# A vision tower's attention: the causal mask of the score blocks as zeros written by Pool instead of a product of TensorE

## The chip, the cores and the metric

One core of a Trainium2 chip runs the whole kernel. The metric is the device time of one execution in microseconds (us). A core has five engines, each with its own queue of instructions in program order: TensorE (PE, matrix products into PSUM), VectorE (DVE), ScalarE (ACT), GpSimd (Pool; it doesn't touch PSUM here) and SyncE (SP, transfers). They meet only at semaphores: an instruction can raise one when it ends, and an engine can wait until one has reached a value.

## The reference

```python
h = tok(x)                            # x: (2, 1, 1024, 256)
h = h + attn(layernorm(h))
h = h + ffn(layernorm(h))             # 8 experts, two of them per token

# attn: 16 heads, content part 16 wide, rotary part 32 wide, over 1024 tokens, for 2 images
q = concat([q_content, q_rope]); k = concat([k_content, k_rope])
scores = einsum('bhqd,bhkd->bhqk', q, k) / sqrt(48)
scores = where(tril(ones(T, T)), scores, -inf)
attn = softmax(scores, axis=-1)
out = einsum('bhqk,bhkd->bhqd', attn, v)
```

The causal mask is what the change is about: a query attends to no key later than itself. Wherever a score has a key later than its query, its exponential must count as zero.

## The kernel before, in words

The program has three parts in a row: `prepare` (token weights, norms, low-rank projections, constants), `attention`, and `experts`. Only the first two are touched.

`attention` goes over 32 heads: 16 heads in G = 4 groups of J = 4, each group for two images (a "half" is one group of one image). The first three groups are one loop (`Fori`) on each engine, the last one is written out behind it, so its waits are on constants while those of the loop are on values computed in registers.

For each head the scores are computed twice. Once in the orientation queries x keys, only to take each query's maximum (`maximum` on TensorE, line 521, and its reduction on VectorE, line 761): twelve chunks X0 to X11 of up to 512 keys. The maxima are turned (`turn_maxima`, event M) and put into two extra rows of the operand `qa`, so that the second computation, keys x queries (`score`, line 550, events S), comes out with the maximum subtracted. `steps()` lists its twelve steps: `c` is a chunk of 512 queries, `kt` a tile of 128 keys, and `lo` the column from which queries of the chunk aren't all ahead of the keys. For c = 0 the four steps 0 to 3 hold a diagonal block of 128 x 128, at columns `lo` to `lo + P`; for c = 1 these are steps 8 to 11. In such a block, half the pairs have to go.

`score` writes two products, `kst` times `qa` and times `qb` (high and low parts), into one of two PSUM banks `sc`. In a diagonal step a third product follows (line 564): the identity in bfloat16 times `mask_kq`, a constant tile with -2^100 in the masked triangle, adds that to the block. ScalarE's `exponential` (line 664) waits for `score_ps` and writes `prob[:, u, lo:W]` in float32, with `exp_done`. `values` (line 567, events V0 to V3) multiplies `prob` with the values into `acc`: V0 takes steps 0 to 2, V1 3 and 4, V2 5 to 8, V3 9 to 11, and waits for `exp_done` of each step.

The maxima have a mask of their own, `mask_qk` (line 538), which stays. The chunk X needs `max_taken` of the chunk two before it, since there are two PSUM banks for it.

The order of all this is written out by hand in `slot` (line 395), and every engine picks its own events out of it:

```python
    order = """S2 S3 V0 X0 S4 T1 X1 L1 X2 S5 P0 X3 S6 V1 S7 X4 X5 P1 S8 X6 X7 S9 X8 X9
               P2 S10 X10 X11 S11 V2 U0 M0 V3 K0 N0 N1 O0"""
```

X, T, M and L belong to the next head; N0 and N1 are the scores' steps 0 and 1 of the next head; U and K (transposes and operands) belong to the head after it; P is a projection for the next half (at most three a head: `TILES` gives 3, 3, 2, 0 for the four heads of a half, and the last half has none); O turns the output. Where one pass of this order is meant, the text says slot.

Pool has two tasks in it. On T and K it makes a second copy of the queries (`second_queries`, line 711): it waits for ScalarE's copy (`qa_ready`) and adds a zero column `nothing` to 48 x 512 elements. On P it does the rotary arithmetic of one tile of tokens (`arrange`, line 476: five products and sums). Everything in Pool's queue is done in this order.

Of the kernel before, what the change touches and what calls it, by code (L numbers as in the profile page):

```python
# [18 lines left out]
ALU = mybir.AluOpType  # L19
# [3 lines left out]
P = 128  # L23
# [5 lines left out]
HD = CON + ROPE  # L29
# [6 lines left out]
ROWS = LOW + HD  # L36
TOKH = 128
W = 512
# [42 lines left out]
def prepare(nc, d, k):  # L81

    with ExitStack() as ctx:
# [54 lines left out]
        with nc.Block() as block:  # L138
# [28 lines left out]
            @block.gpsimd  # L167
            def _(pool):
                step = Chain(pool, pool_step)
                step.did(pool.memset(k["ident"][:], 0.0))  # L170
                step.did(pool.memset(mask1[:], 0.0))
                step.did(pool.memset(mask2[:], 0.0))
                step.did(pool.memset(lowrow[:], -1.0))
                step.settle()
                step.did(pool.affine_select(out=k["ident"][:], in_=k["ident"][:], compare_op=ALU.not_equal, fill=1.0,
                                            base=0, pattern=[[-1, P]], channel_multiplier=1))

                step.did(pool.affine_select(out=mask1[:], in_=mask1[:], compare_op=ALU.is_ge, fill=-BIG,
                                            base=0, pattern=[[-1, P]], channel_multiplier=1))
                step.did(pool.affine_select(out=mask2[:], in_=mask2[:], compare_op=ALU.is_ge, fill=-BIG,  # L180
                                            base=0, pattern=[[1, P]], channel_multiplier=-1))
                step.did(pool.memset(lowrow[0:KVR, :], 0.0))
                step.settle()
                pool.tensor_copy(k["ident_b"][:], k["ident"][:])
                pool.tensor_copy(k["mask_qk"][:], mask1[:])
                pool.tensor_copy(k["mask_kq"][:], mask2[:]).then_inc(const_ready, 1)

                for n in range(POOL_WEIGHTS, NW):
                    tiles = slice(4 * n, 4 * n + 4)
                    pool.wait_ge(x_in[n], 16)  # L190
                    pool.wait_ge(wt_ready, 1)
                    pool.tensor_tensor(k["h"][:, tiles, :], xin[:, tiles, :],
                                       wt[:, tiles].rearrange("p (t a) -> p t a", a=1).to_broadcast([P, 4, D]),
                                       ALU.mult).then_inc(h_weighted, 1)

                step.did(pool.memset(k["vst"][:], 0.0))
                step.settle()
                step.did(pool.memset(k["vst"][:, :, :, :, CON:CON + 1], 1.0))
                step.settle()
# [184 lines left out]
CH = list(chunks())  # L384
ST = list(steps())
NC, NS = len(CH), len(ST)
EARLY = [x for x in range(NC) if CH[x][0] < 4]
LATE = [x for x in range(NC) if CH[x][0] >= 4]
RAWS = BT
# [37 lines left out]
def attention(nc, k):  # L427
# [3 lines left out]
    with ExitStack() as ctx:  # L431
        def sb(name, shape, dt=F32):
            return ctx.enter_context(nc.sbuf_tensor(name, shape, dt))

        def sem(name):
            return ctx.enter_context(nc.semaphore(name))
# [11 lines left out]
        osb = sb("osb", [P, 2 * P])  # L448
        rcp = sb("rcp", [P, BT])
        nothing = sb("nothing", [HD, 1])  # L450
        kst, qa, qb = k["kst"], k["qa"], k["qb"]
        xn, qc, kv, vst, att = (k[n] for n in ("xn", "qc", "kv", "vst", "att"))
        ident, ident_b, mask_qk, mask_kq = (k[n] for n in ("ident", "ident_b", "mask_qk", "mask_kq"))
# [6 lines left out]

        (proj_done, raw_ready, arr_ready, qk_turned, khi_ready, klo_ready, qa_ready, qa2_ready, qb_ready, max_ps, max_taken,
         mcol_ready, m_turned, mrow_ready, mrow2_ready, score_ps, exp_done, av_done, o_taken, o_turned, att_ready,
         pool_step, dve_step, o_step, arr_step, first_arr, pads_ready, pad_step) = (sem(n) for n in (
             "proj_done", "raw_ready", "arr_ready", "qk_turned", "khi_ready", "klo_ready", "qa_ready", "qa2_ready", "qb_ready",
             "max_ps", "max_taken", "mcol_ready", "m_turned", "mrow_ready", "mrow2_ready", "score_ps", "exp_done", "av_done",
             "o_taken", "o_turned", "att_ready", "at_pool_step", "at_dve_step", "o_step", "arr_step", "first_arr", "pads_ready", "pad_step"))

        def next_half(g, b):

# [22 lines left out]
        with nc.Block() as block:  # L492
            @block.tensor
            def _(pe):
# [55 lines left out]
                def score(hd, r, u):  # L550
                    c, kt, lo = ST[u]
                    if kt == 0:
                        pe.wait_ge((mrow_ready, mrow2_ready)[c], 1 + hd + 1)
                    if not (isinstance(hd, int) and hd * NS + u < 2):
                        pe.wait_ge(exp_done, 1 + hd * NS + (u - 1))
                    left = min(lo, W - FULL)
                    q = slice(c * W + left, (c + 1) * W)
                    key = slice(kt * P, (kt + 1) * P)
                    out = sc[u % 2]
                    diagonal = kt >= 4 * c  # L560
                    pe.matmul(out[:, left:W], kst[:, r, key], qa[:, r, q], start=True, stop=False)  # L561
                    last = pe.matmul(out[:, left:W], kst[0:ROWS, r, key], qb[:, r, q], start=False, stop=not diagonal)  # L562
                    if diagonal:
                        last = pe.matmul(out[:, lo:lo + P], ident_b[:], mask_kq[:], start=False, stop=True)  # L564
                    last.then_inc(score_ps, 1)

                def values(hd, j, b, v):

                    if v == 0:
                        pe.wait_ge(o_taken, 1 + hd)  # L570
                    for u in range(*VALUES[v]):
                        c, kt, lo = ST[u]
                        pe.wait_ge(exp_done, 1 + hd * NS + (u + 1))
                        for i in range(lo // P, 4):
                            last = pe.matmul(acc[32 * i:32 * i + 32, c * P:(c + 1) * P], vst[:, b, kt, j, :],  # L575
                                             prob[:, u, i * P:(i + 1) * P], start=(kt == 0), stop=(kt == 4 * c + i))
                    last.then_inc(av_done, 1)
# [126 lines left out]
            @block.gpsimd  # L704
            def _(pool):

                for i, pad in enumerate((kst[HD - CON:LOW], qa[HD - CON:LOW], qb[0:LOW])):
                    pool.memset(pad.bitcast(F32), 0.0).then_inc(pad_step, 1)
                    pool.wait_ge(pad_step, i + 1)
                pool.memset(qk[:].rearrange("p b t j s x -> p (b t j) (s x)")[:, :, HD:LOW], 0.0).then_inc(pads_ready, 1)  # L710
                def second_queries(hd, r, hh):

                    cols = slice(hh * W, (hh + 1) * W)
                    pool.wait_ge(qa_ready, hd * 2 + (hh + 1))
                    pool.wait_ge(qa2_ready, 1 + hd * 2 + hh)

                    pool.tensor_tensor(qa[LOW:ROWS, r, cols], qa[0:HD, r, cols].bitcast(F32),  # L717
                                       nothing[:].to_broadcast([HD, W]), ALU.add).then_inc(qa2_ready, 1)

                def group(g, last):  # L720
                    for hd, half, j, b, events in slots(g, last):

                        arranged = half * BT + (0 if last and b == B - 1 else TILES[j][0])
                        copied = hd * 2 + 3
                        for what, i in events:
                            if what == "P":
                                arranged = arranged + 1
                                pool.wait_ge(qa2_ready, 1 + copied)
                                arrange(pool, pool_step, half * BT + i, half + 1, 1 - b, i, arr_ready)
                            elif what == "T":  # L730
                                copied = copied + 1
                                pool.wait_ge(arr_ready, 1 + arranged)
                                second_queries(hd + 1, (j + 1) % 2, i)
                            elif what == "K":
                                copied = copied + 1
                                pool.wait_ge(arr_ready, 1 + arranged)
                                second_queries(hd + 2, j % 2, i)

                head_start(pool, arr_ready, qa2_ready)
                pool.wait_ge(pads_ready, 2)  # L740
                for hh in range(2):
                    second_queries(0, 0, hh)
                second_queries(1, 1, 0)
                pool.wait_ge(qa2_ready, 4)
                pool.wait_ge(first_arr, BT)
                with pool.Fori(0, G - 1) as g:
                    group(g, False)
                group(G - 1, True)

            @block.vector  # L750
# [595 lines left out]
```

## Time and profile before

| | us |
|---|---|
| median of three runs | 1048.36 |
| the runs | 1046.74, 1049.66, 1048.36 |
| the profiled execution, its own time | 1046.74 |
| its span | 1046.7 |
| TensorE busy | 974.6 |
| VectorE busy | 581.1 |
| ScalarE busy | 447.6 |
| Pool busy | 257.9 |

The span is the time from the first to the last instruction. TensorE's busy time counts a product from its start to its modelled end, and successive products overlap, so the sum says more about occupancy than about what is gained when one goes. The attention runs from about 87 to 728 us of the span.

### The profile page before, as it was taken

How to read it: one execution, taken by the hardware profiler on the slowest of the kernel's cores; microseconds unless marked ns; L12 is line 12 of the kernel's file. 1: busy time of each engine (PE TensorE's matmuls, PEld its weight loads, DVE VectorE, ACT ScalarE, POOL GpSimd, SP SyncE). 2: the span in 40 equal slices, each digit the busy share in tenths (PEclk: the TensorE clock that was granted, in tenths of full speed). 3: DMA queues.
4: the chain of work that ended last, by engine and by line, in shares of the span. 5: the costliest groups of instructions: out<-in, count | busy, mean ns of one | idle time of the engine just before them, and what ended most of it. 6: DMA issues, size and time to landing. Idle time of an engine off the chain costs nothing. (4 is left out here: it accounts for less than half of the span.)

```text
span 1046.7 us, 22239 instructions
## 1 busy us (share of the span) xinstructions
PE 974.6 (93%) x7302; PEld 755.6 (72%) x7302; DVE 581.1 (56%) x1253; ACT 447.6 (43%) x1014; POOL 257.9 (25%) x396
## 2 busy tenths in 40 slices
PE   5576999999899999899999999999887999999998
PEld 2454777777677777677777777776656888888887
DVE  2656456556455556455655565662857455545445
ACT  2232554554455455345455455454342333333232
POOL 2021342342343333243343243010311101111010
PEclk9586999999899999899999999999978999999999
DMA  8000000000000000000000000000101001010002
GB/s 229 1 1 0 2 2 2 2 2 1 5 2 2 2 3 1 4 2 2 2 2 2 2 1 1 2 2 15 59 1 61 1 1 61 1 58 2 0 0 80
DMA packets 16345, 16.09 MB, mean 15 GB/s; under 512 B 5488, under 2 KB 12912, under 8 KB 16240
## 3 DMA queue, kind: packets, MB, share of 16 engines
q1 hardware_dynamic: 16240, 14.69, 4.6%
q8 instruction: 65, 1.06, 0.4%
q14 instruction: 40, 0.33, 0.1%
HBM read 12.59 MB, written 2.10 MB: 14 GB/s over the span
## 5 line engine op out<-in xcount | busy, mean ns | idle before, releaser
L764 DVE TENSOR_REDUCE pmax<-mxp 128x1 f32<-128x512 f32 (+3 forms) x384 | 200.4, 555 | 205.3 <-PE mxp L536 119.5
L672 ACT ACTIVATE prob<-sc 128x512 f32<-128x512 f32 (+3 forms) x384 | 186.0, 493 | 186.1 <-PE sc L564 101.8
L561 PE MATMUL sc<-qa,kst 114*128 114x512 f32 (+2 forms) x384 | 169.9, 442 | 9.0 <-issue 6.5
L535 PE MATMUL mxp<-kst,qa 112*128 112x512 f32 (+2 forms) x384 | 158.1, 412 | 7.7 <-DVE qb L758 3.4
L717 POOL TENSOR_TENSOR qa<-qa,nothing 48x512 fp32r<-48x512 f32 x64 | 66.3, 1036 | 349.7 <-ACT qa L658 339.5
L562 PE MATMUL sc<-qb,kst 112*128 112x512 f32 (+2 forms) x384 | 135.0, 351 | 0.0
L536 PE MATMUL mxp<-kst,qb 112*128 112x512 f32 (+2 forms) x384 | 133.8, 355 | 0.0
L575 PE MATMUL acc<-prob,vst 128*32 128x128 f32 x2304 | 110.0, 279 | 0.0
L1085 ACT ACTIVATE sg<-pc 128x512 f32<-128x512 f32 x64 | 38.1, 597 | 167.3 <-PE pc L72 167.3
L1163 DVE TENSOR_TENSOR hm<-sg,pc 128x512 f32<-128x512 f32 x64 | 43.9, 688 | 117.5 <-ACT sg L1085 117.5
L535 PEld LDWEIGHTS mxp<-kst,qa 112*128 112x128 f32 x384 | 75.2, 196 | 36.3 <-issue 15.1
L70 PE MATMUL pc<-yh,guh 128*128 128x512 f32 x256 | 101.0, 395 | 0.0
L71 PE MATMUL pc<-yl,guh 128*128 128x512 f32 x256 | 100.7, 393 | 0.0
L72 PE MATMUL pc<-yh,gul 128*128 128x512 f32 x256 | 100.3, 392 | 0.0
L561 PEld LDWEIGHTS sc<-qa,kst 114*128 114x128 f32 x384 | 76.0, 198 | 30.3 <-issue 19.7
L575 PEld LDWEIGHTS acc<-prob,vst 128*32 128x32 f32 x2304 | 75.6, 109 | 22.7 <-issue 14.3
L70 PE MATMUL pc<-dnh,hmh 128*128 128x256 f32 x256 | 73.4, 287 | 6.5 <-DVE h L1173 6.5
L536 PEld LDWEIGHTS mxp<-kst,qb 112*128 112x128 f32 x384 | 75.3, 196 | 5.5
L562 PEld LDWEIGHTS sc<-qb,kst 112*128 112x128 f32 x384 | 74.4, 194 | 0.1
L71 PE MATMUL pc<-dnl,hmh 128*128 128x256 f32 x256 | 73.2, 286 | 0.0
L72 PE MATMUL pc<-dnh,hml 128*128 128x256 f32 x256 | 73.1, 286 | 0.0
L923 POOL TENSOR_TENSOR gul<-gu,guh 128x1024 fp32r<-128x1024 f32 x8 | 19.1, 2385 | 219.0 <-ACT dnh L1062 219.0
(187 smaller groups left out, 1698.2 us busy)
## 6 DMA issues: line engine op xcount, KB each, us to landing
gu<-in_guT SPq DMA_DIRECT2D x8, 512.0 KB, 4.9
xT<-in_xT SPq DMA_DIRECT2D x4, 512.0 KB, 6.8
xin<-in_x SPq DMA_DIRECT2D x4, 512.0 KB, 9.6
dn<-in_dnT SPq DMA_DIRECT2D x8, 256.0 KB, 5.7
out_h<-h SPq DMA_DIRECT2D x4, 512.0 KB, 2.9
wkr<-in_W_krope SPq DMA_DIRECT2D x1, 512.0 KB, 5.8
wqx<-in_W_qrope SPq DMA_DIRECT2D x1, 256.0 KB, 6.1
wo<-in_W_o SPq DMA_DIRECT2D x1, 256.0 KB, 2.8
```

Source lines behind the costliest of these rows:

```text
L70: pe.matmul(out, sh, mh, start=first, stop=False)
L71: pe.matmul(out, sh, ml, start=False, stop=False)
L72: return pe.matmul(out, sl, mh, start=False, stop=last)
L535: pe.matmul(out[:, 0:full], qa[0:ROWS, r, q], keys, start=True, stop=False)
L536: last = pe.matmul(out[:, 0:full], qb[:, r, q], keys, start=False, stop=not diagonal)
L561: pe.matmul(out[:, left:W], kst[:, r, key], qa[:, r, q], start=True, stop=False)
L562: last = pe.matmul(out[:, left:W], kst[0:ROWS, r, key], qb[:, r, q], start=False, stop=not diagonal)
L575: last = pe.matmul(acc[32 * i:32 * i + 32, c * P:(c + 1) * P], vst[:, b, kt, j, :], prob[:, u, i * P:(i + 1) * P], start=(kt == 0), stop=( ...
L672: act.activation(prob[:, u, lo:W], sc[u % 2][:, lo:W], ACT.Exp, scale=SCALE).then_inc(exp_done, 1)
L717: pool.tensor_tensor(qa[LOW:ROWS, r, cols], qa[0:HD, r, cols].bitcast(F32), nothing[:].to_broadcast([HD, W]), ALU.add).then_inc(qa2_ready, 1)
L764: dve.tensor_reduce(k["pmax"][:, ck, t:t + 1], mxp[x % 2][:, 0:w], AX.X, ALU.max).then_inc(max_taken, 1)
L1163: dve.tensor_tensor(hm[:, r, fc, :], sg[:, r, fc, :], ps[2 * fc + 1][:], ALU.mult).then_inc(hm_ready, 1)
```

## The change

The mask product of the score blocks goes. Instead, once ScalarE has written a diagonal step's exponentials, Pool writes zeros over the masked triangle of its 128 x 128 block in `prob` (`affine_select`, in place), and `values` waits for that as well. `mask_kq`, its copy in `prepare` (line 186) goes; `const_ready` is raised by the copy ahead of it.

```diff
+DIAGONAL = [u for u in range(NS) if ST[u][1] >= 4 * ST[u][0]]
...
+        tick = sb("tick", [HD, 1])
...
-                    diagonal = kt >= 4 * c
                     pe.matmul(out[:, left:W], kst[:, r, key], qa[:, r, q], start=True, stop=False)
-                    last = pe.matmul(out[:, left:W], kst[0:ROWS, r, key], qb[:, r, q], start=False, stop=not diagonal)
-                    if diagonal:
-                        last = pe.matmul(out[:, lo:lo + P], ident_b[:], mask_kq[:], start=False, stop=True)
-                    last.then_inc(score_ps, 1)
+                    pe.matmul(out[:, left:W], kst[0:ROWS, r, key], qb[:, r, q], start=False, stop=True).then_inc(score_ps, 1)
...
                         pe.wait_ge(exp_done, 1 + hd * NS + (u + 1))
+                        if u in DIAGONAL:
+                            pe.wait_ge(cut_done, hd * len(DIAGONAL) + (DIAGONAL.index(u) + 1))
...
                                        nothing[:].to_broadcast([HD, W]), ALU.add).then_inc(qa2_ready, 1)
+                    pool.wait_ge(qa2_ready, 1 + hd * 2 + (hh + 1))
+
+                def cut(hd, u):
+
+                    if u in DIAGONAL:
+                        block = prob[:, u, ST[u][2]:ST[u][2] + P]
+                        pool.wait_ge(exp_done, 1 + hd * NS + (u + 1))
+                        pool.tensor_tensor(tick[:], nothing[:], nothing[:], ALU.add)
+                        pool.affine_select(out=block, in_=block, compare_op=ALU.is_ge, fill=0.0, base=0,
+                                           pattern=[[1, P]], channel_multiplier=-1).then_inc(cut_done, 1)
+                        pool.wait_ge(cut_done, hd * len(DIAGONAL) + (DIAGONAL.index(u) + 1))
...
                         for what, i in events:
-                            if what == "P":
+                            if what == "S":
+                                cut(hd, i)
+                            elif what == "N":
+                                cut(hd + 1, i)
+                            elif what == "P":
...
+                for u in range(2):
+                    cut(0, u)
                 with pool.Fori(0, G - 1) as g:
```

There are eight cuts a head, 256 in all, at the place of each diagonal S or N in Pool's order.

## Rows read from the trace of the kernel before

**Rows 1.** page: busy times per engine; granted clock of the 40 slices

```profile
PE 974.6 (93%) x7302; PEld 755.6 (72%) x7302; DVE 581.1 (56%) x1253; ACT 447.6 (43%) x1014; POOL 257.9 (25%) x396
...
PEclk9586999999899999899999999999978999999999
```

**Rows 2.** TensorE's groups: busy us, mean ns | idle before

```profile
L564 PE MATMUL sc<-mask_kq,ident_b 128*128 128x128 bf16 x256 | 59.4, 232 | 0.0
```

**Rows 3.** TensorE's timeline, slot without projections: start us, us, instruction

```profile
408.39 0.39 PE L561 MATMUL sc<-qa,kst 114*128 114x256 f32 x1
...
409.28 0.86 PE L575 MATMUL acc<-prob,vst 128*32 128x128 f32 x18
...
409.75 0.39 PE L575 MATMUL acc<-prob,vst 128*32 128x128 f32 x4
410.07 0.38 PE L535 MATMUL mxp<-kst,qa 112*128 112x256 f32 x1
...
417.85 0.23 PE L564 MATMUL sc<-mask_kq,ident_b 128*128 128x128 bf16 x1
418.01 0.50 PE L535 MATMUL mxp<-kst,qa 112*128 112x512 f32 x1
```

**Rows 4.** timeline of ScalarE, the same slot

```profile
406.88 0.59 ACT L658 ACTIVATE qa<-prep 48x512 fp32r<-48x512 f32 x1
...
409.12 0.38 ACT L672 ACTIVATE prob<-sc 128x256 f32<-128x256 f32 x1 [0.40 <-PE sc L564]
```

**Rows 5.** timeline of VectorE, the same slot, the reduction of X6

```profile
417.26 0.69 DVE L764 TENSOR_REDUCE pmax<-mxp 128x1 f32<-128x512 f32 x1 [0.62 <-PE mxp L536]
```

**Rows 6.** timeline of TensorE, a slot with projections, without and behind a mask

```profile
355.83 0.40 PE L562 MATMUL sc<-qb,kst 112*128 112x512 f32 x1
356.06 0.40 PE L535 MATMUL mxp<-kst,qa 112*128 112x512 f32 x1
356.29 0.39 PE L536 MATMUL mxp<-kst,qb 112*128 112x512 f32 x1
...
358.36 0.23 PE L564 MATMUL sc<-mask_kq,ident_b 128*128 128x128 bf16 x1
358.40 0.47 PE L535 MATMUL mxp<-kst,qa 112*128 112x512 f32 x1
358.71 0.40 PE L536 MATMUL mxp<-kst,qb 112*128 112x512 f32 x1
```

**Rows 7.** timeline of Pool, the kernel's start

```profile
1.16 0.10 POOL L173 MEMSET lowrow<- 128x1 f32 x1
1.51 0.29 POOL L175 TENSOR_SCALAR_AFFINE_SELECT ident<-ident 128x128 f32<-128x128 f32 x1 [0.24 <-POOL lowrow L173]
```

**Rows 8.** timeline of Pool, around the slot of rows 3

```profile
400.33 0.88 POOL L485 TENSOR_TENSOR ros<-raw,sin 128x128 f32<-128x128 f32 x2
401.29 0.46 POOL L488 TENSOR_TENSOR qk<-roc,ros 128x128 f32<-128x128 f32 x1
...
407.67 1.03 POOL L717 TENSOR_TENSOR qa<-qa,nothing 48x512 fp32r<-48x512 f32 x1 [5.52 <-ACT qa L658]
```

**Rows 9.** timelines of Pool and of TensorE, before the first head

```profile
92.23 1.03 POOL L717 TENSOR_TENSOR qa<-qa,nothing 48x512 fp32r<-48x512 f32 x1 [6.55 <-ACT qa L658]
...
93.37 0.77 PE L535 MATMUL mxp<-kst,qa 112*128 112x512 f32 x1 [2.45 <-POOL qa L717]
```

**Rows 10.** timelines of TensorE and Pool, slots with P2: V3, P2's last add

```profile
345.94 0.85 PE L575 MATMUL acc<-prob,vst 128*32 128x128 f32 x12
...
365.36 0.45 POOL L489 TENSOR_TENSOR qk<-roc,ros 128x128 f32<-128x128 f32 x1
...
366.28 0.85 PE L575 MATMUL acc<-prob,vst 128*32 128x128 f32 x12
```

**Rows 11.** timeline of TensorE behind the branch of the loop

```profile
429.46 0.58 PE L561 MATMUL sc<-qa,kst 114*128 114x256 f32 x1 [3.56 <-issue]
...
430.98 1.51 PE L575 MATMUL acc<-prob,vst 128*32 128x128 f32 x18
```

More of the change, by code:

```diff
@@ L184, in _ @@
                 pool.tensor_copy(k["ident_b"][:], k["ident"][:])
-                pool.tensor_copy(k["mask_qk"][:], mask1[:])
-                pool.tensor_copy(k["mask_kq"][:], mask2[:]).then_inc(const_ready, 1)
+                pool.tensor_copy(k["mask_qk"][:], mask1[:]).then_inc(const_ready, 1)
                 for n in range(POOL_WEIGHTS, NW):
@@ L462, in attention @@
          mcol_ready, m_turned, mrow_ready, mrow2_ready, score_ps, exp_done, av_done, o_taken, o_turned, att_ready,
-         pool_step, dve_step, o_step, arr_step, first_arr, pads_ready, pad_step) = (sem(n) for n in (
+         pool_step, dve_step, o_step, arr_step, first_arr, pads_ready, pad_step, cut_done) = (sem(n) for n in (
              "proj_done", "raw_ready", "arr_ready", "qk_turned", "khi_ready", "klo_ready", "qa_ready", "qa2_ready", "qb_ready",
              "max_ps", "max_taken", "mcol_ready", "m_turned", "mrow_ready", "mrow2_ready", "score_ps", "exp_done", "av_done",
-             "o_taken", "o_turned", "att_ready", "at_pool_step", "at_dve_step", "o_step", "arr_step", "first_arr", "pads_ready", "pad_step"))
+             "o_taken", "o_turned", "att_ready", "at_pool_step", "at_dve_step", "o_step", "arr_step", "first_arr", "pads_ready", "pad_step", "cut_done"))
         def next_half(g, b):
```

## The prediction

> **What bounds the kernel now.** I read the page's busy times and its slices first, then TensorE's list of instruction groups, then the timeline of one head of the attention, one engine after the other. TensorE is busy 93% of the span, Pool 25% [rows 1]. The 256 mask products that go cost 59.4 us of "busy" [rows 2], but products overlap, so this is not what they are worth: what counts is when the next one starts. The attention holds 32 heads (16 heads, 2 images), each one pass of the hand-written order ("slot" below). A slot with the next half's projections takes 20.3 us (V3 at 345.94 to the next at 366.28) [rows 10]. The slot's events on TensorE are in order, so any event that starts late pushes all later ones, unless a later wait is longer anyway.
>
> Two stretches of a slot matter. In the first, S2, S3, V0, X0 run at 408.39 (S2), 409.28 (V0), 410.07 (X0) [rows 3]. V0 multiplies the exponentials of steps 0, 1 and 2, and step 2's exponential is only two events old: ScalarE does it from 409.12 to 409.50 [rows 4], and TensorE takes it at 409.75 [rows 3]. So the time between an exponential and its use is at its shortest here. In the second, X4 to X11 with S8 to S11 between them, the maxima of VectorE set the pace in slots without projections: the reduction of X6 starts at 417.26 and takes 0.69, and X8, which needs its bank, starts at 418.01, 0.06 after; the mask product ahead of X8 starts at 417.85, 0.16 before it, though without a wait the next product starts 0.04 after a mask [rows 3, 5, 6].
>
> **What the removal gives.** In the order L562, L535, L536 at 512 columns without a mask the starts are 0.23 and 0.23 apart (355.83, 356.06, 356.29). Behind a mask they are 0.04 (358.36 to 358.40) and then 0.31 (358.40 to 358.71) [rows 6]: the short mask doesn't cover the next weight load, so a mask that nothing else hides costs 0.04 + 0.31 - 0.23 = 0.12, not its 0.05 of columns. If every one of 256 were worth that, the gain would be 31 us. But:
> - S0, S1, S2, S3 (four a head): they stand ahead of V0, and V0's end is set by the cut (below), so they give nothing of their own.
> - S8: worth 0.12 where a projection (P1) lies between X5 and S8, so that X6 isn't waiting for VectorE: 21 slots (7 halves, three slots each). In the other 11 X6 waits for VectorE as X8 does, zero.
> - S9: zero everywhere, X8 waits for VectorE's reduction.
> - S10: 0.12 in the 14 slots with P2 ahead of it, zero in 18.
> - S11: V2 stands behind it. I take 0.07, between the 0.04 of the start behind a mask and the full 0.12, in all 32.
>
> Sum: 21 x 0.12 + 14 x 0.12 + 32 x 0.07 = 2.5 + 1.7 + 2.2 = 6.4 us. Bounds: 4 (S11 at zero) to 8 (at 0.12).
>
> **What the cuts cost.** A cut is four things in Pool's queue: the wait for the exponential, the small add into `tick` (48x1), the select on 128x128, and a wait for its own end before the next. The select takes 0.29 (the first at the start, 128x128 float32) [rows 7]; this is the same operation and shape, so I take it. The tick has no row: the one-element memset is 0.10; from below that is its bound; from above, an add of 128 elements takes 0.46 and one of 512 takes 1.03, which drawn back to one element leaves 0.27 [rows 7, 8]. I take 0.15, as the memset is nearest in size. The wait for itself: Pool's add at 401.29 starts 0.08 after the product it waits for ended (400.33 + 0.88) [rows 8]; the queries' copy, with three waits against registers in front of it, starts 0.20 after ScalarE's end (406.88 + 0.59 to 407.67) [rows 4, 8]; the first select after a wait, at the start, began 0.25 after its release (1.16 + 0.10 to 1.51) [rows 7]. I take 0.14. One cut thus repeats every p = 0.14 + 0.15 + 0.29 = 0.58, with ends 0.08 + 0.10 + 0.29 = 0.47 and 0.20 + 0.27 + 0.29 = 0.76.
> [...]
>
> Where do they stand in Pool's queue? Behind K0's `second_queries`, which runs 407.67 to 408.70 [rows 8], come cut 0 and cut 1 (N0, N1), then cut 2 and cut 3. Exponential 0 is done before that, so Pool starts at 408.70 and is the bound for the whole train: cut 2 ends at 408.70 + 3p = 410.44. Its input (409.50 in the profile, some 0.07 earlier in the new kernel) is there before cut 2 starts, at 409.86. From Pool's end to TensorE's start a wait took 0.11 (92.23 + 1.03 to 93.37) [rows 9]: step 2's products start at 410.55 instead of 409.75, and X0, 0.32 behind them, at 410.87 instead of 410.07 [rows 3]. So V0 delays each slot by 3p - 0.94 = 0.80, with ends 0.47 and 1.34. Nothing later absorbs it: X0 to X4 follow one another on TensorE, and the VectorE loop starts from X4. K0's place is fixed by the transposes of the maxima (M0) through ScalarE, and TensorE's path from M0 to X0 is also unchanged, so the delay is per slot and new in each.
>
> This holds in 28 slots. Not in the two behind the loop's branch, where TensorE waits 3.56 for its own jump and Pool has long cut 0 and 1; there V0 starts at 430.98 at half clock and even step 2 is cut in time [rows 11]; nor in the first and the last head, where no `second_queries` stands in front. Of the 28, 7 lie in the last, unrolled group, whose waits are on constants: there I take p = 0.48 and a delay of 0.5.
> Sum: 21 x 0.80 + 7 x 0.5 = 20.3 us.
>
> **The other new waits.** V1 needs cut 3 (ends 411.0, V1 starts some 3 us later): hidden. V2 needs cut 8, V3 cuts 9 to 11. In the 14 slots with P2, Pool's `arrange` of P2 ends at 365.36 + 0.45 = 365.81, and cuts 10 and 11 queue behind it: 365.81 + 2p = 366.97, against V3's start at 366.28 and its last products some 0.4 later [rows 10]. So V3 ends about 0.3 later there. But K0 doesn't move with it (ScalarE hands over K0's queries by M0), and V0 is held by K0's end plus three cuts, so V3's stall falls into the wait that V0 has anyway: cost zero, and 14 x 0.3 = 4 if that cover fails. The `arrange` of P0 and P1, the second `second_queries` (T1) and Pool's other customers have one to several us to spare. The added wait behind `second_queries` stands before a wait that comes later. The mask copy in `prepare` is 0.3 us at the start, and TensorE waits long for other things: zero.
>
> **Sum.** +20.3 - 6.4 = +13.9 us. The profiled execution's own time is 1046.74, its span 1046.7; the median of the three runs, 1048.36, lies 1.6 above, and the change adds to either alike. On the median: 1062.3. With p at 0.47 everywhere: 28 x 0.47 - 6.4 = +6.8, 1055. With p at 0.76 (0.6 in the last group, delay 0.86): 21 x 1.34 + 6 - 6.4 = +27.7, 1076.
>
> **Rivals.**
> - *Pool keeps up* (faster). If successive cuts overlap and wake at once, so that 3p is under 0.94, thus p under 0.31, V0 isn't held; X0 even moves up by about 0.15 for the masks of S2 and S3: -6.4 - 28 x 0.15 = -10.6, 1038. For it: two adds of 0.46 in a row take 0.88, so Pool begins one before the last is done [rows 8]. Against: those have no wait between them, each cut waits for its own end, and the select's own 0.29 leaves nothing for the rest. Chance 0.05.
> - *Both meet* at p about 0.39: delay 0.23, 28 x 0.23 = 6.4, no change, 1048. It needs a tick and a wait of 0.10 together. Chance 0.06.
> - *A dearer select*: on live data, with PE and ScalarE on the same tiles, 0.46 as for Pool's adds of that size [rows 8]: p = 0.75 or more, and with the select's set-up again each time (0.25 instead of 0.14) 0.86: delay 1.64, 28 x 1.64 - 6.4 = +39.5, 1088. Against: the adds read two operands. Chance 0.10.
> - *The clock.* Rows: after a gap of 3.56 the 18 products of V0 take 1.51 at the half clock (1.2 GHz) instead of 0.86 at 2.4 [rows 3, 11]. If a stall of 0.8 in each slot had the same effect for V0 alone, it would add 28 x 0.65 = 18: 1080, and more if longer. Against: the waits here are well under the ones after which this trace shows the lower clock, and the slices show 8 or 9 tenths through all waits of the attention but the jumps [rows 1]. Chance 0.02. The Trainium skill (TensorE: Matmul & The Clock Gate, A second HAM failure mode: psum-queue depth-cycling) says that frequent micro-idles between groups of products alone can bring the clock down; this trace shows no such case in its waits under 1 us.
>
> **How the numbers follow.** My forecast, Pool's train holding V0, has 0.77: 1055 to 1076 with 1062 in it. A measurement of this kernel can't tell less than 0.3% (3.1 us) from no change. Faster takes the first rival, 0.05; same the second and a little of the forecast's lower end, 0.07; slower the rest, 0.88. Range 1053 to 1077: below it lie the two first rivals, above it most of the dearer select.
>
> **What would show it.** In the new trace V0's products come in three bunches, the last 0.11 after a select of Pool, and the list of TensorE's waits names Pool for L575 (the values), 28 times about 0.5 to 0.9 and some 14 at V3. Select to select in a train from N0 to S3: 0.58 apart (0.47 to 0.76), with select 0.29 and tick 0.10 to 0.27. Slots without projections grow by some 0.7, with P0 to P2 by some 0.5. X6 to X8 stays at 1.5. Wrong would be: V0 without a wait for Pool (then the first rival), V0 waiting for cut 0 for longer than the train explains, a select over 0.4, or half clock within a slot.

## The result, and the profile after

The changed kernel takes 1073.91 us (median; 1072.92 to 1075.71), the kernel before 1048.81 in the same comparison: ratio 1.0249, 95% interval 1.023 to 1.0269. It is slower by 25.1 us. The forecast was slower, 1062.3, with a range of 1053 to 1077: the sign and the place are right, the time is in the range, and the size is almost twice the 13.9 us of the sum. Times are medians.

The page of the changed kernel, its busy times and the granted clock of the slices:

```profile
PE 978.0 (91%) x7046; PEld 744.9 (69%) x7046; DVE 585.5 (55%) x1253; ACT 447.4 (42%) x1014; POOL 365.2 (34%) x907
...
PEclk9676899999899999899999999999988999999999
```

The groups of instructions on Pool (busy us, mean ns | idle before, releasers):

```profile
L726 POOL TENSOR_SCALAR_AFFINE_SELECT prob<-prob 128x128 f32<-128x128 f32 x256 | 73.0, 285 | 0.0
L725 POOL TENSOR_TENSOR tick<-nothing 48x1 f32<-48x1 f32 x256 | 47.8, 187 | 112.1 <-ACT prob L671 82.9 <-POOL prob L726 21.4 <-POOL qa L716 4.7
```

Against [rows 1], TensorE's busy time has gone up by 3.4 us though 256 products are gone (x7302 to x7046), and Pool's by 107. The 59.4 us of [rows 2] are nowhere to be seen in the time.

Head 15 of the changed kernel, the one that [rows 3, 4, 8] show of before. Pool first (start us, us, instruction [idle <-releaser]):

```profile
424.07 1.04 POOL L716 TENSOR_TENSOR qa<-qa,nothing 48x512 fp32r<-48x512 f32 x1 [2.75 <-ACT qa L657]
425.31 0.19 POOL L725 TENSOR_TENSOR tick<-nothing 48x1 f32<-48x1 f32 x1 [0.20 <-POOL qa L716]
425.45 0.28 POOL L726 TENSOR_SCALAR_AFFINE_SELECT prob<-prob 128x128 f32<-128x128 f32 x1
425.95 0.19 POOL L725 TENSOR_TENSOR tick<-nothing 48x1 f32<-48x1 f32 x1 [0.21 <-ACT prob L671]
...
426.58 0.19 POOL L725 TENSOR_TENSOR tick<-nothing 48x1 f32<-48x1 f32 x1 [0.21 <-POOL prob L726]
426.72 0.28 POOL L726 TENSOR_SCALAR_AFFINE_SELECT prob<-prob 128x128 f32<-128x128 f32 x1
```

TensorE in the same stretch:

```profile
425.79 0.43 PE L574 MATMUL acc<-prob,vst 128*32 128x128 f32 x8 [0.19 <-ACT prob L671]
426.43 0.42 PE L574 MATMUL acc<-prob,vst 128*32 128x128 f32 x6 [0.21 <-POOL prob L726]
427.06 0.41 PE L574 MATMUL acc<-prob,vst 128*32 128x128 f32 x4 [0.21 <-POOL prob L726]
427.57 0.38 PE L536 MATMUL mxp<-kst,qa 112*128 112x256 f32 x1
```

The queries' copy ends at 425.11, and three cuts follow it, 0.63 apart from tick to tick (425.31, 425.95, 426.58). V0, before one run of 18 products from 409.28, stands in three bunches of 8, 6 and 4, each right behind the end of a select (cut 0 ends at 425.73 and the first bunch starts at 425.79, cut 2 ends at 427.00 and the last bunch starts at 427.06). Two of these rows name ScalarE as the releaser, as its exponential of step 2 ended at about the same time; but neither cut 1 nor V0's first step needs that one, both need the end of cut 0. X0 stands 0.51 behind the last bunch, not 0.32 as in [rows 3].

The list of TensorE's waits puts 8.1 us down to Pool for the values, in 40 waits of at most 0.3 each. The forecast had 28 of 0.5 to 0.9: the delay is spread over three short waits a head, and part of it lies under products that are still ending.

One other thing does not show in that head. Three stretches of the same trace (us from and to, length, TensorE's busy time and instructions, granted clock, then the DMA share and GB/s):

```profile
176.60:180.00 3.40, 3.40 (x14) 0.51 0.02 5
180.10:197.00 16.90, 15.85 (x136) 1.00 0.01 1
197.10:200.50 3.40, 3.40 (x16) 0.50 0.00 0
```

TensorE's timeline at the first of them:

```profile
175.91 0.41 PE L574 MATMUL acc<-prob,vst 128*32 128x128 f32 x4 [0.20 <-POOL prob L726]
...
177.15 0.78 PE L561 MATMUL sc<-qa,kst 114*128 114x512 f32 x1
...
180.25 0.48 PE L561 MATMUL sc<-qa,kst 114*128 114x512 f32 x1
```

Directly behind V0's waits in heads 3 and 4, the clock is halved for a short stretch: a product of 512 columns takes 0.78 at half clock and 0.48 at the full one. In the kernel before, the attention is at the full clock in one piece between the loop's jumps:

```profile
110.00:268.00 158.00, 154.39 (x1360) 1.00 0.01 2
276.00:428.00 152.00, 149.28 (x1315) 1.00 0.01 2
437.00:710.00 273.00, 271.31 (x2384) 1.00 0.01 2
```

From the starts of products in both traces, the 24.7 us that the 30 heads 1 to 30 take longer (from the maxima's transposes M to the next head's) fall on three parts of the order:

```
us longer than before                M to X0    X0 to X4    X4 to next M
21 heads of the loop                  +22.9       +3.4         -4.3
2 heads at the loop's jumps            +0.8       -2.3         -0.7
7 heads of the last group              +5.9       +0.1         -0.9
```

M to X0 has the delay of V0 by Pool's cuts (called the hold from here on), X0 to X4 the stretches at half clock (+1.6 each in heads 3 and 4), X4 to M the gain of S8 to S11. Of the rest of the profiled execution's 27.3 us, +3.0 lies before head 1 and -0.4 behind head 30. Before head 1 the clock changes several times in every execution; a second execution of the same kernel stood at -1.1 there.

### The profile page after: what moved, and what is told of

Same layout as the page of the kernel before. It is cut to its first block and busy times, and to the rows that moved or that the text cites. A ratio compares the mean times of both kernels' runs of the same rounds, so it can differ in the third digit from the quotient of the medians.

```text
span 1074.0 us, 22991 instructions
## 1 busy us (share of the span) xinstructions
PE 978.0 (91%) x7046; PEld 744.9 (69%) x7046; DVE 585.5 (55%) x1253; ACT 447.4 (42%) x1014; POOL 365.2 (34%) x907
## 3 DMA queue, kind: packets, MB, share of 16 engines
q8 instruction: 63, 1.03, 0.4%
## 5 line engine op out<-in xcount | busy, mean ns | idle before, releaser
L574 PE MATMUL acc<-prob,vst 128*32 128x128 f32 x2304 | 125.5, 282 | 14.7 <-POOL prob L726 8.1
L562 PE MATMUL sc<-qb,kst 112*128 112x512 f32 (+2 forms) x384 | 136.2, 355 | 0.0
L574 PEld LDWEIGHTS acc<-prob,vst 128*32 128x32 f32 x2304 | 71.6, 110 | 62.5 <-POOL prob L726 28.5
L725 POOL TENSOR_TENSOR tick<-nothing 48x1 f32<-48x1 f32 x256 | 47.8, 187 | 112.1 <-ACT prob L671 82.9
L562 PEld LDWEIGHTS sc<-qb,kst 112*128 112x128 f32 x384 | 75.2, 196 | 1.6
```

Source lines behind the costliest of these rows:

```text
L725: pool.tensor_tensor(tick[:], nothing[:], nothing[:], ALU.add)
```

## The experiments

Each kernel stands beside runs of the kernel before on the same chip (their medians are 1047.6 to 1049.4), and its ratio is to these. Where a head is given, it is from the starts in the trace, and heads are counted from 0.

**No cuts at all**: what the removal alone is worth.

```diff
-                        if u in DIAGONAL:
-                            pe.wait_ge(cut_done, hd * len(DIAGONAL) + (DIAGONAL.index(u) + 1))
...
-                    pool.wait_ge(qa2_ready, 1 + hd * 2 + (hh + 1))
...
-                    if u in DIAGONAL:
+                    if False:
```

> The mask products of the score blocks are gone and no cut is made at all (the scores' causal mask is left out, so the diagonal blocks' later keys keep their exponentials); Pool and the values have no new wait. My theory: a mask is worth what the following product gains: 6.4 us from S8, S10, S11, and 0.15 us a head from N0 to X0, 4.8 us; together -11 us, so 1037 to 1038. Rival a (every mask worth 0.12 us): -31, 1018. Rival b (TensorE isn't the bound, masks worth nothing): 1048.

1031.52, ratio 0.9858 (0.9818 to 0.9898): -16.6, some 6 us more than expected. In the trace, heads 1 to 30 save 13.6: 4.4 between X4 and M and 3.4 between M and X0 in the 21 loop heads (0.2 of it is lost from X0 to X4), 1.6 in the last seven, and 4.5 at the two jumps, where the stretch at half clock is half as long (3.4 and not 6.8 us each). Another 1.2 lies before head 1 and 2.9 behind head 30, where the change touches only the last head. So per head the theory's prices hold (0.36 a loop head), rival a would have given 0.96 and is out, and what comes on top lies at the jumps and outside the heads, which no step of mine priced.

**Both masks**: the cost of the cuts alone.

```diff
+                pool.tensor_copy(k["mask_kq"][:], mask2[:]).then_inc(const_ready, 1)
...
+                    diagonal = kt >= 4 * c
...
+                    if diagonal:
+                        last = pe.matmul(out[:, lo:lo + P], ident_b[:], mask_kq[:], start=False, stop=True)
```

> The mask products stay as in the kernel before, and Pool makes its cuts as well. My theory: from the maxima's transposes to X0 a head takes 1.0 to 1.07 us longer in the 21 loop heads and 0.8 in 7 others, held by Pool's train of cuts, and nothing is gained: +28 us and up to 4 from stretches at the lower clock, 1076 to 1081, thus 3 to 7 us above the changed kernel. Rival (it is the missing products that hurt, by a lower clock or otherwise): below the changed kernel's 1074.

1075.78, ratio 1.0256 (1.0209 to 1.0303): +27.7. M to X0 is 23.4 longer in the loop heads and 6.0 in the last seven, as in the changed kernel, although every mask product is there. So the cuts cost 28 to 29 us (27.7 by the medians, 29.4 by the sum of M to X0), and the missing products are not the harm. It lies only 1.9 above the changed kernel, under the expected 3 to 7, and the runs of the two kernels overlap (1071.05 to 1078.78 against 1072.92 to 1075.71). What the removal gives shows in the trace: X4 to M is 0.1 us shorter than before over the 21 loop heads, against 4.3 in the changed kernel.

V0 of one head of this kernel, TensorE:

```profile
342.72 0.43 PE L579 MATMUL acc<-prob,vst 128*32 128x128 f32 x8
343.34 0.42 PE L579 MATMUL acc<-prob,vst 128*32 128x128 f32 x6 [0.20 <-POOL prob L731]
343.97 0.41 PE L579 MATMUL acc<-prob,vst 128*32 128x128 f32 x4 [0.20 <-POOL prob L731]
```

The bunches are again 0.63 apart.

**V0 later**, with the cuts, and as a control in the kernel before:

```diff
-    order = """S2 S3 V0 X0 S4 T1 X1 L1 X2 S5 P0 X3 S6 V1 S7 X4 X5 P1 S8 X6 X7 S9 X8 X9
+    order = """S2 S3 X0 S4 T1 V0 X1 L1 X2 S5 P0 X3 S6 V1 S7 X4 X5 P1 S8 X6 X7 S9 X8 X9
```

> The changed kernel with V0 behind X0, S4 and T1 in TensorE's order instead of ahead of them; all engines read the same order, only TensorE's changes by it. My theory: V0 reaches step 2 after the cut is there, so the hold of V0 goes in every head, and what is left is the gain of 11 us less the wait of V3 for cuts 10 and 11 in 14 heads, 0.3 us each, which the hold covered before: -6.5, about 1042, range 1038 to 1046. Rival (the cost lies in contention or in TensorE's doubled waits): it stays over 1060.

> The kernel before with V0 behind X0, S4 and T1, as a control. My theory: V0 isn't held by anything there, so the place makes no difference: 1048.8 within 3. Rival (the new order is better by itself and would explain a gain of the kernel with cuts): under 1044.

With cuts 1046.52, ratio 0.9982 (0.9961 to 1.0002), 27 below the changed kernel: the hold is gone, and the list of TensorE's waits no longer names Pool for the values. It is 4.5 above the expected 1042 and 0.5 outside the range. The control is 1053.09, ratio 1.0049 (1.0024 to 1.0074), 5 above before, just outside what I expected: the new place itself costs some 0.2 a loop head and 0.07 in the last group; why is not shown. So the 1046.5 is what the changed mask makes of an order that is worse by itself: 6.6 less than its control, as the theory has it. But the traces divide this otherwise. Heads 1 to 30 take 6.9 less than in the control, of which only 1.6 lie in the 21 loop heads, 0.8 in the last seven, and 4.4 at the two jumps, where the half clock lasts 3.4 and not 6.8 us each, as in the kernel without cuts.

**A second tick** in each cut: each cut of the train is longer by 0.14.

```diff
-                        pool.tensor_tensor(tick[:], nothing[:], nothing[:], ALU.add)
+                        pool.tensor_tensor(tick[:, 0:1], nothing[:], nothing[:], ALU.add)
+                        pool.tensor_tensor(tick[:, 1:2], nothing[:], nothing[:], ALU.add)
```

> The changed kernel with a second small add in each cut (48x1, into a column of its own). My theory, Pool's train of cuts behind K0's copy holds V0: each cut repeats 0.14 us later, V0's third part comes 0.42 us later in 28 heads, +11.8 us, 1084 to 1088. Rival (the hold is the way from the exponential through the wait, or TensorE's own doubled waits, and Pool's queue has room): at most 0.14 us a head, 1074 to 1078.

1103.32, ratio 1.0537 (1.0489 to 1.0585). Theory and rival were both wrong on the time: +29 over the changed kernel, not +12. The train does what the theory says. Pool in one head:

```profile
437.04 0.19 POOL L725 TENSOR_TENSOR tick<-nothing 48x1 f32<-48x1 f32 x1 [0.20 <-POOL qa L716]
...
437.82 0.19 POOL L725 TENSOR_TENSOR tick<-nothing 48x1 f32<-48x1 f32 x1 [0.21 <-ACT prob L671]
```

TensorE in the same head:

```profile
437.66 0.43 PE L574 MATMUL acc<-prob,vst 128*32 128x128 f32 x8 [0.34 <-POOL prob L727]
438.44 0.42 PE L574 MATMUL acc<-prob,vst 128*32 128x128 f32 x6 [0.35 <-POOL prob L727]
439.22 0.41 PE L574 MATMUL acc<-prob,vst 128*32 128x128 f32 x4 [0.36 <-POOL prob L727]
```

Ticks and bunches stand 0.78 apart, and heads whose clock stays up are 0.4 to 0.7 longer than in the changed kernel. M to X0 is longer by 13.8 us over the 28 heads, near the 11.8 of the theory. But in ten of the heads X0 to X4 is 1.3 to 1.6 longer than before as well, and there the clock is halved behind V0, which adds 11.4 us over what the changed kernel has of it. Three of these ten stretches:

```profile
353.30:356.70 3.40, 3.40 (x17) 0.50 0.02 5
373.70:377.10 3.40, 3.34 (x17) 0.51 0.01 2
527.30:530.70 3.40, 3.40 (x15) 0.51 0.02 5
```

**The gaps filled**: the same kernel with products that nobody needs, in V0's waits.

```diff
+                        if v == 0 and u in (1, 2):
+                            for _ in range(2):
+                                pe.matmul(acc[0:32, 2 * P:4 * P], vst[:, b, 0, j, :], prob[:, 0, 2 * P:4 * P], start=True, stop=True)
```

> As two_ticks, with four products more in V0 whose result nobody reads: two of 256 columns ahead of the wait for step 1 and two ahead of step 2, where TensorE stands idle for Pool. The trace of two_ticks shows ten stretches of 3.41 us at half the clock inside the attention beside those at the loop's jumps, the changed kernel's shows two. Theory: the waits for Pool leave TensorE so little to do that its clock is halved now and then; with the gaps filled these stretches go, at most 3 are left, and the time falls from 1103 to 1086 to 1093, though there is more work. Rival (these stretches come by themselves, or from something else): ten again, 1103 or more.

1090.90, ratio 1.0399 (1.0359 to 1.0439): 12.4 faster than without the extra products, as the theory had it. None of the ten stretches is left (stretches of TensorE, granted clock behind the busy time):

```profile
140.00:278.00 138.00, 133.40 (x1126) 1.00 0.01 2
290.00:449.00 159.00, 153.99 (x1301) 1.00 0.01 2
460.00:700.00 240.00, 232.42 (x1949) 1.00 0.01 2
```

Head 4, which took 23.0 us with two ticks, now takes 21.6. That shows the cause: waits well under 1 us (0.34 to 0.36), three in a row, made the clock fall, and work in them keeps it up.

**The tick alone**, the select left out of each cut:

```diff
-                        pool.tensor_tensor(tick[:], nothing[:], nothing[:], ALU.add)
-                        pool.affine_select(out=block, in_=block, ...).then_inc(cut_done, 1)
+                        pool.tensor_tensor(tick[:], nothing[:], nothing[:], ALU.add).then_inc(cut_done, 1)
```

> The changed kernel with the select left out of each cut (the scores' mask is left out by it); the small add raises cut_done, and all waits of the values stay. Theory, the length of Pool's train: each cut repeats 0.28 us earlier, step 2 is ready 0.8 us earlier, V0 is held by 0.1 to 0.4 us instead of 1.05, no stretch at the lower clock: 1035 to 1043. Rival (TensorE's doubled waits or the hand-over cost the time, whatever Pool does between): over 1055.

1050.46, ratio 1.0010 (0.9988 to 1.0031): between theory and rival, in the range of neither. Ticks stand 0.39 apart, as Pool's timeline shows:

```profile
411.48 0.19 POOL L725 TENSOR_TENSOR tick<-nothing 48x1 f32<-48x1 f32 x1 [0.20 <-POOL qa L716]
411.87 0.19 POOL L725 TENSOR_TENSOR tick<-nothing 48x1 f32<-48x1 f32 x1 [0.20 <-POOL tick L725]
412.26 0.19 POOL L725 TENSOR_TENSOR tick<-nothing 48x1 f32<-48x1 f32 x1 [0.20 <-ACT prob L671]
```

TensorE in the same head has V0 in one piece:

```profile
411.73 1.18 PE L574 MATMUL acc<-prob,vst 128*32 128x128 f32 x18
413.02 0.38 PE L536 MATMUL mxp<-kst,qa 112*128 112x256 f32 x1
```

M to X0 is 5.43 in this head (15), against 5.06 before, 4.91 without cuts and 6.16 in the changed kernel: against no cuts the hold is 0.5, where I had expected at most 0.4. No stretch at half clock lies in the heads but at the jumps. Over the 1031.5 of no cuts, M to X0 adds 10.9 us in the 21 loop heads and 2.1 in the last seven, which gives 1044.5; some 4 us of the 6 that are left lie before the first head in the trace (its S2 at 110.8 against 106.4), and 1.8 at the jumps. Of the 1.25 us a head that cuts add to M to X0 over no cuts, the select is 0.73, about six tenths; the rest is waiting and tick.

**K0 behind cuts 0 and 1** in Pool's order:

```diff
+                        events = [e for e in events if e[0] != "K"] + [e for e in events if e[0] == "K"]
```

> The changed kernel with Pool's copy of the queries (K0) behind cuts 0 and 1 instead of ahead of them. Theory: cuts 0 and 1 come earlier, but each only behind its exponential, and K0's 1.03 us then stand between cut 1 and cut 2; step 2's cut ends about 0.75 us later, 28 heads: +21 us by itself, and more stretches at half clock, 5 to 12 of them at 1.5 to 2 us: 1095 to 1120. Rival (the sum of Pool's work counts, not its order): 1074.

1133.00, ratio 1.0787 (1.0752 to 1.0822): the direction and the mechanism as expected, the time 13 us above the expected range. One head, TensorE:

```profile
454.90 0.71 PE L574 MATMUL acc<-prob,vst 128*32 128x128 f32 x14
457.29 0.41 PE L574 MATMUL acc<-prob,vst 128*32 128x128 f32 x4 [1.68 <-POOL prob L726]
```

Steps 0 and 1 go in one run now, and step 2 waits 1.68 for the cut that stands behind K0's copy. M to X0 is 1.05 longer than in the changed kernel (44.8 against 22.9 over the 21 heads, both against before), where 0.75 was expected, and in 19 heads X0 to X4 is 1.3 to 2.8 longer than before, at half clock, where 5 to 12 were expected: over the changed kernel 22 + 5 from the place (loop and last group) and 29 from the clock. The same work of Pool in another order, 59 us slower.

**The changed kernel again**, for a second trace.

> The changed kernel once more, unchanged, for a second trace. If the two stretches at half clock inside the attention belong to the kernel, a few (0 to 4) are there again, at other heads; the hold of V0 is 1.05 us in each head as before; 1071 to 1076.

1071.58 in its one run. M to X0 is 22.5 longer in the loop heads; one stretch at half clock is there (172.50 to 175.90, granted clock 0.50), in head 3, which had one in the first trace too, and not at another head as I had expected. So the hold is the same in both executions, and the stretches are few and not always as many.

**V0 and V1 joined** at V1's place: the kernel before, the changed one, and the changed one with Pool's P2 behind cut 11.

```diff
-VALUES = ((0, 3), (3, 5), (5, 9), (9, NS))
+VALUES = ((0, 5), (5, 9), (9, NS))
-    order = """S2 S3 V0 X0 S4 T1 X1 L1 X2 S5 P0 X3 S6 V1 S7 X4 X5 P1 S8 X6 X7 S9 X8 X9
-               P2 S10 X10 X11 S11 V2 U0 M0 V3 K0 N0 N1 O0"""
+    order = """S2 S3 X0 S4 T1 X1 L1 X2 S5 P0 X3 S6 V0 S7 X4 X5 P1 S8 X6 X7 S9 X8 X9
+               P2 S10 X10 X11 S11 V1 U0 M0 V2 K0 N0 N1 O0"""
...
+                        third = [e for e in events if e[0] == "P"][2:]      # in Pool's order, the third kernel alone
+                        events = [e for e in events if e not in third]
+                        at = events.index(("S", NS - 1)) + 1
+                        events = events[:at] + third + events[at:]
```

> The kernel before with V0 and V1 joined into one event at V1's place (steps 0 to 4 together), so that values are taken in three parts instead of four. My theory: one changeover of TensorE less, 0.15 to 0.25 us a head as the late V0 cost about 0.2 more: -5 to -8 us, 1040 to 1043. Rival (no effect of changeovers): 1048.

> The changed kernel with V0 and V1 joined at V1's place. My theory: cut 2 has 3 us more, the hold of V0 is gone; what remains is the removal's gain (1031.5 without cuts), the joined values' -5 to -8, and the last values' wait for cuts 10 and 11 in 14 heads, +4: 1027 to 1032. Rival (cuts disturb in other ways too): over 1040.

> As three_v, and Pool does the rotary work of P2 behind cut 11 instead of ahead of cut 10. My theory: the wait of the last values goes too, 14 x 0.3 = 4 us less than three_v. Rival: the arranged rows come too late for the turns (T of the fourth head, U of the third), then as three_v or slower.

Before with joined values: 1043.97, ratio 0.9962 (0.9942 to 0.9983), -3.6: 0.1 a head in the loop, less than expected. Changed with joined values: 1035.12, ratio 0.9891 (0.9850 to 0.9932), 3 above the expected range and well under the rival's 1040. With P2 behind: 1033.65, ratio 0.9876 (0.9836 to 0.9917). So the change of mask, which costs 25 us in the given order, gains about 9 in this one (1043.97 to 1035.12), and the last kernel is the fastest of all that mask the scores. In the traces of these two, heads 1 to 30 differ by 5.5 us, and 2.6 of these lie at the jumps, where one stretch at half clock is 3.4 and not 6.8 us long. The last values' wait went from M to N0 as expected (2.07 with it, 1.75 without, in the heads with P2), and M to X0 in these heads from 4.52 to 4.21. So the 0.3 a head are real, and heads 1 to 30 take 4.2 us less; but the medians differ by 1.5 and not 4, less than the runs of either kernel scatter (2.4 us each), so the 4 us are not shown in the whole time. The busy line of the last kernel:

```profile
PE 950.3 (92%) x7046; PEld 748.1 (73%) x7046; DVE 583.3 (57%) x1253; ACT 447.9 (43%) x1014; POOL 366.5 (36%) x907
```

Pool is as busy as in the changed kernel (366.5 to 365.2), and the list of TensorE's waits doesn't name its cuts: they cost little or nothing here. (This order with no cuts at all was not measured.)

## Why the prediction was right or wrong

**What bounds, and where the change bites: right.** V0 behind Pool's train of cuts behind K0's copy, in three bunches; nothing between X0 and X4 absorbs it. The late V0 and the joined values take the cost away, the kernel with both masks keeps it.

**The hold of V0: the mechanism right, the term too small.** 20.3 us were summed, 28.8 measured (22.9 + 5.9). Per loop head 0.80 became 1.09 on average (1.07 in the second trace). The tick-to-tick distance was 0.63 and not 0.58: +0.16 for three cuts, from the wait for its own end (0.20 to 0.21 and not 0.14; the rival row, the copy behind three waits, was the nearer one), while the tick stood 0.14 and the select 0.285 as taken. The hand-over to TensorE took 0.06 and not the 0.11 of [rows 9]: -0.05. And the term that I left out: behind a bunch of values that begins after a wait, X0 starts 0.51 later, not the 0.32 that hold inside a flowing run: +0.19. In the last group the ticks are 0.51 apart and the hold 0.8, where p = 0.48 and 0.5 were taken: there too.

The trace also shows where the 0.51 comes from. X0 has four waits in front of it (lines 524 to 528), and in the loop TensorE's sequencer computes a threshold for each (register instructions of 0.06 to 0.07 us). In head 15 these start at 427.06, 427.19, 427.33 and 427.46, the first together with the last bunch, as the sequencer can't run ahead of V0's own wait; X0 starts at 427.57, behind the fourth. In the kernel before they start at 409.56 to 409.96, beginning ahead of the four products of step 2 (409.75), so less of them is left behind those. In the last group, where the thresholds are constants, X0 starts 0.34 behind the last four products (710.48 to 710.82). No run changes these waits alone, so this is read from the traces and not tested.

**That the time lies inside the range is in part luck.** The range was wide for the sake of p (up to 0.76), which was measured as 0.63. The longer p accounts for some 3 of the 11 us between the sum and the measured change; the restart of X0 (0.19 in each of 21 heads, 4 us) and the clock (3 us) stood in no term, and the room made for p held them. The forecast had also named half clock within a slot as a sign of being wrong.

**What the removal gives: right, in the sum and in its parts.** 6.4 us were summed for S8 to S11, 6.0 measured between X4 and M in the 30 heads. In loop heads with P2, S8 gave 0.13, S9 nothing, S10 0.12 and S11 0.08, where 0.12, 0, 0.12 and 0.07 were taken. [Rows 6] show S8 and its mask in head 12 of the kernel before; this is the product ahead of that mask, and then the same place in the changed kernel, both from TensorE's timeline:

```profile
358.11 0.40 PE L562 MATMUL sc<-qb,kst 112*128 112x512 f32 x1
```

```profile
372.84 0.40 PE L562 MATMUL sc<-qb,kst 112*128 112x512 f32 x1
373.07 0.40 PE L536 MATMUL mxp<-kst,qa 112*128 112x512 f32 x1
373.31 0.39 PE L537 MATMUL mxp<-kst,qb 112*128 112x512 f32 x1
```

From L562 to X6's second product it is 0.47 (372.84 to 373.31) and not 0.60 (358.11 to 358.71). The start of X6 alone shows only 0.05 of that, as most of what a mask costs lies behind the product that follows it.

**The clock: wrong.** The forecast gave it 0.02, on the ground that waits here are well under those after which the trace of before shows the lower clock. That was an argument from absence, since the trace had no chain of short waits. In the changed kernel it happened in two heads of one execution and in one of the other, 1.6 us each. That is 3 of the 25 us; but with waits only 0.14 longer each it was ten heads, with one wait of 1.68 nineteen, and filling the gaps took all ten away. With the tick alone there was none. It was not a rival in whose place the forecast stood but a term on top of it, growing much faster than the waits.
The Trainium skill (TensorE: Matmul & The Clock Gate, A second HAM failure mode: psum-queue depth-cycling) says that frequent micro-idles between groups of products can make the clock go down and up again. By it the traces agree, with the three idle times of 0.34 to 0.36 us in V0 above; I had weighed the rule too lightly.

**V3's wait in heads with P2, absorbed: right.** It is there (M to N0 2.07 instead of 1.75), and M to X0 is the same as in heads without it (6.16 on average for both). Where the hold is gone, the cover is too, as the forecast said: with the late V0, M to X0 is 4.51 in heads with P2 and 4.22 in the others. V3 of one such head and the X0 behind it, TensorE:

```profile
380.82 1.17 PE L574 MATMUL acc<-prob,vst 128*32 128x128 f32 x12
...
386.11 0.38 PE L536 MATMUL mxp<-kst,qa 112*128 112x256 f32 x1 [0.20 <-issue]
```

The select that V3 waits for, on Pool:

```profile
381.24 0.28 POOL L726 TENSOR_SCALAR_AFFINE_SELECT prob<-prob 128x128 f32<-128x128 f32 x1
```

Against [rows 10], V3 takes 1.17 and not 0.85; X0 stands 6.27 behind M (379.84).

**The heads at the jumps: free, as said** (+0.8 for both in M to X0). The stretch at half clock there falls differently from execution to execution: between the two executions of the changed kernel, X0 to X4 in the two jump heads differs by 1.0 and 0.6 us. That, and the start before head 1 (from -1.1 to +3.0 against before), is why single traces of one kernel differ by several us.

## What to carry to other kernels

Work that is moved to an idle engine isn't priced by how idle it is, but by what stands ahead of it in that engine's queue and how soon its result is used: here 0.3 us of select became 1.09 us a head, since three cuts stood behind a 1.03 us copy and their user came two events after the exponentials. Place the use where the result has been ready for long, and the same change gains. Price a new chain of short waits on TensorE twice, once as time and once as clock, and price the restart behind each wait by a row that follows a wait: where the next instructions have waits of their own with computed thresholds, these now stand behind the first wait and no longer beside running work.

## What of the hardware I had not expected

- Waits of TensorE of 0.34 to 0.36 us, three in a row, in about one head in three brought half clock behind them (granted 0.50 and 0.51), at 1.3 to 1.6 us a time; with products that nobody needs in the gaps it stays at 1.00, and the kernel is 12.4 us faster for doing more.
- A Pool instruction behind a wait for Pool's own previous result starts 0.20 to 0.21 after it inside the loop, where thresholds are in registers. In the last group, where they are constants, it starts 0.08 after, and the whole cut repeats in 0.51 and not 0.63.
- A mask product of 128 columns between products of 512 costs 0.12 to 0.13 us of the path (S8, S10 in heads with P2), 0.08 ahead of V2 (S11), and nothing at all where VectorE's reductions set the pace (S9). In the loop, four waits with computed thresholds put X0 0.51 behind a bunch that itself had to wait, against 0.32 in a flowing run.
